# Group statistics of images 2 to 7 from averaging products on TensorE to block transpositions and sums on VectorE

## The chip, the cores and the metric

The kernel runs on the 8 cores of one Trainium2 chip. The batch of 32 images is cut into 8 times 4; the cores do not exchange anything. A time is the device time of the slowest core in microseconds (us). One core has TensorE (PE; its weight loads are listed as PEld), VectorE (DVE), ScalarE (ACT), GpSimd (POOL) and SyncE (SP), each with its own queue of instructions that it takes in order.

## The reference, cut to what matters

Two attention blocks follow each other, on `x` of shape (32, 128, 32, 32) in float32. Each begins with a group norm over the channels: 32 groups of 4 channels in the first block, 8 groups of 16 in the second.

```python
xg = x.reshape(b, GROUPS, c // GROUPS, h, w)
mean = jnp.mean(xg, axis=(2, 3, 4), keepdims=True)
var = jnp.var(xg, axis=(2, 3, 4), keepdims=True)
xn = ((xg - mean) * jax.lax.rsqrt(var + EPS)).reshape(b, c, h, w)
xn = xn * gamma[None, :, None, None] + beta[None, :, None, None]
q, k, v = x_r @ Wq.T + bq, x_r @ Wk.T + bk, x_r @ Wv.T + bv      # x_r: xn as (b, 1024, 128)
attn = softmax(einsum('bnc,bmc->bnm', q, k) * c ** -0.5)
out = einsum('bnm,bmc->bnc', attn, v) @ Wo.T + bo
x = x + out                                                       # as (b, c, h, w)
```

## The kernel before

A core treats its 4 images in both blocks as 8 pieces of work, f = 0 to 7 (f = 0 to 3 is block 0, f = 4 to 7 block 1 on the results of block 0); in this document "image f" is such a piece of work. An image lies in SBUF as 128 channels on the partitions by 1024 tokens. The program is a software pipeline written out by hand for each engine: an `opening` (image 0 and the start of image 1), and then `step(a)` for a = 1 to 8, each with 8 slots, one for each tile of 128 tokens of image a. Step 1 begins at slot 3, since the opening has its first three slots. Order within an engine is the order of the code; engines meet by semaphores alone.

A slot of TensorE is: scores of tile `slot` (six products of 512 columns as a high and low split, in one of two score banks), then transposes of four probability tiles for two blocks of keys (two groups of four 128x128, in the one bank `ps_trans`), then products of transposed probabilities with values (six of 512 columns), the last for what the slot before transposed. Between them lie the projections of image a + 1: q0, v0 and q1 at the end of slots 5 to 7 (`AT_END`), v1 at the end of slot 0 and v2 behind the scores of slot 1 of the next step. The transposes of a slot may start a group of four when VectorE's low half of the slot before is done (`trans_emptied`, lines 781 and 1043).

VectorE's slot is, in this order: what belongs to the norm, the reciprocal of the row sum of the tile before (L1035), an output half in slots 3 and 7 (L1057), low parts of projections (L999, L1017), in slot 1 the statistics (L923, L930), then the maxima of the tile (L1027) and the two low halves of the transposed probabilities (L1043). ScalarE's slot is: high parts of projections, one division of a tile of probabilities (L569), the two high halves of the transposed probabilities (L549), the exponential of the tile (L562), and in slot 3 the normalisation of the next image (L518). GpSimd divides three tiles of a step (L432), and normalises the next image (L440, L458).

The norm of image a + 1 is spread over step a. In slot 1 VectorE takes the mean and variance of every channel (`bn_stats`, `bn_aggr`). At the end of TensorE's slot 1 a product with a 128x128 matrix of group weights (`averager`) gives each channel its group's mean (`average`, L685). At the head of VectorE's slot 2, `spreads` forms the channel's variance plus its squared distance from the group mean; behind TensorE's transposes of slot 2 a second such product gives the group's variance; behind the maxima of slot 2 VectorE adds eps (`variance`, L953). GpSimd raises that to the power -0.5 (L426, one column) ahead of its first division in the step, and at the head of VectorE's slot 3 `gain_and_shift` (L962, L964) makes the factor and the offset of each channel. Step 1 does this a slot later (`late`). For image 2 statistics and mean lie in the opening.

## Time and profile before

| | |
|---|---|
| median of 3 runs | 282.68 us (282.65 to 285.85) |
| the profiled execution | 285.02 us |
| its span, slowest core | 283.2 us (the other cores 280.0 to 283.2) |
| TensorE busy | 277.1 us, 98% |
| VectorE busy | 221.2 us, 78% |
| ScalarE busy | 210.1 us, 74% |
| GpSimd busy | 71.6 us, 25% |
| averaging products (L685), all 8 images | 32 matmul records, 0.21 to 0.25 us each |
| power (L426) | 8 times 0.55 us |

The profile is of one execution, on its slowest core. The time of the run is longer than the span by what lies before the first and behind the last instruction. A float32 product appears as two matmul records, so the 16 averaging products are 32 records. Matmuls are pipelined: their durations overlap, and what a product costs is read from the distance between starts.

### The profile page before, as it was taken

The numbers are of one execution on the slowest core, as the hardware profiler recorded it, in microseconds if no ns is written. First come the engines' busy times: TensorE is split into PE (matmuls) and PEld (weight loads), VectorE is DVE, ScalarE is ACT, GpSimd is POOL, SyncE is SP. The second block draws the span as 40 slices with busy tenths as digits, with TensorE's granted clock in tenths as the row PEclk, the third lists the DMA queues.
The fourth block names the chain that finished last, engine by engine and source line by source line (L and its number), as shares of the span: only waits on it lengthen the run. The fifth ranks groups of instructions, "written<-read, shape, count | busy, mean of one in ns | idle before, by whom it ended". The sixth has DMA issues, their size and how long they took to land.

```text
span 283.2 us, 4390 instructions; the slowest of 8 cores (280.0 to 283.2 us)
## 1 busy us (share of the span) xinstructions
PE 277.1 (98%) x1553; PEld 236.1 (83%) x1553; DVE 221.2 (78%) x487; ACT 210.1 (74%) x352; POOL 71.6 (25%) x82
## 2 busy tenths in 40 slices
PE   7999999999999999999999999999999999999994
PEld 7978888888888888888888888888888888888882
DVE  2799877688897779878797888977798786977662
ACT  1458766888769886788769887698867887679741
POOL 3539500640045100640036100451006400111000
PEclk9998889999999999999999999999999999999999
DMA  6700000000000000000000000001000010000100
GB/s 172 199 1 2 0 2 1 0 2 0 1 3 0 0 0 2 0 1 2 1 0 2 0 0 2 0 0 46 33 0 2 0 74 0 2 0 2 75 37 37
DMA packets 2181, 5.00 MB, mean 18 GB/s; under 512 B 368, under 2 KB 880, under 8 KB 2160
## 3 DMA queue, kind: packets, MB, share of 16 engines
q1 hardware_dynamic: 2160, 4.73, 5.3%
q8 instruction: 12, 0.20, 0.3%
q14 instruction: 9, 0.07, 0.1%
HBM read 2.63 MB, written 2.10 MB: 17 GB/s over the span
## 4 chain that ended last, share of the span: by engine, by line
PE 95%; DVE 2%; POOL 0%; issue 0%; POOLq 0%; DVEq 0%
PE ps_trans L785 19%; PE ps_out L671 11%; PE ps_out L673 11%; PE ps_out L672 10%; PE ps_scores L755 10%; PE ps_scores L756 10%; PE ps_scores L758 10%; PE ps_front L716 5%; PE ps_scores L644 2%; PE ps_scores L785 1%; PE ps_front L672 1%; PE ps_front L673 1%; PE ps_front L671 1%; PE ps_front L685 1%; PE ps_out L716 1%
## 5 line engine op out<-in xcount | busy, mean ns | idle before, releaser
L549 ACT ACTIVATE probs_t_high<-ps_trans 128x512 fp32r<-128x512 f32 x120 | 65.2, 596 | 32.0 <-PE ps_trans L785 29.5
L1027 DVE CUSTOM_DVE_ANT_0 ps_scores<-ps_scores,row_term 128x1024 f32<-128x1024 f32 x62 | 76.1, 1228 | 10.5 <-PE ps_scores L758 9.5
L1043 DVE TENSOR_TENSOR probs_t_low<-ps_trans,probs_t_high 128x512 fp32r<-128x512 f32 x120 | 77.1, 683 | 8.2 <-ACT probs_t_high L549 7.3
L562 ACT ACTIVATE probs<-ps_scores,neg_max 128x1024 f32<-128x1024 f32 x62 | 69.5, 1120 | 3.3 <-DVE neg_max L1027 3.3
L785 PE MATMUL ps_trans<-identity,probs 128*128 128x128 f32 x480 | 62.7, 274 | 0.0
L785 PEld LDWEIGHTS ps_trans<-identity,probs 128*128 128x128 f32 x480 | 56.2, 141 | 7.3 <-issue 0.2
L671 PE MATMUL ps_out<-probs_t_high,v_high 128*128 128x512 f32 x128 | 55.9, 437 | 0.0
L673 PE MATMUL ps_out<-probs_t_high,v_low 128*128 128x512 f32 x128 | 50.5, 394 | 0.0
L672 PE MATMUL ps_out<-probs_t_low,v_high 128*128 128x512 f32 x128 | 50.4, 393 | 0.0
L755 PE MATMUL ps_scores<-hn_s_high,g_high 128*128 128x512 f32 x122 | 50.3, 412 | 0.0
L756 PE MATMUL ps_scores<-hn_s_low,g_high 128*128 128x512 f32 x122 | 48.3, 396 | 0.0
L432 POOL TENSOR_SCALAR probs<-probs,inv_sum 128x1024 f32<-128x1024 f32 x28 | 31.4, 1125 | 49.5 <-DVE inv_sum L1035 49.5
L569 ACT ACTIVATE probs<-probs,inv_sum 128x1024 f32<-128x1024 f32 x36 | 41.3, 1147 | 0.5 <-DVE inv_sum L1035 0.5
L758 PE MATMUL ps_scores<-hn_s_high,g_low 128*128 128x512 f32 x122 | 38.2, 395 | 0.0
L426 POOL TENSOR_TENSOR rstd<-var_eps,minus_half 128x1 f32<-128x1 f32 x8 | 4.5, 556 | 117.5 <-DVE var_eps L953 117.5
L673 PEld LDWEIGHTS ps_out<-probs_t_high,v_low 128*128 128x128 f32 x128 | 24.1, 188 | 5.7
L758 PEld LDWEIGHTS ps_scores<-hn_s_high,g_low 128*128 128x128 f32 x122 | 23.3, 191 | 5.2
L671 PEld LDWEIGHTS ps_out<-probs_t_high,v_high 128*128 128x128 f32 x128 | 24.3, 190 | 3.7 <-DVE probs_t_low L1043 0.5
L672 PEld LDWEIGHTS ps_out<-probs_t_low,v_high 128*128 128x128 f32 x128 | 24.4, 191 | 2.9
L756 PEld LDWEIGHTS ps_scores<-hn_s_low,g_high 128*128 128x128 f32 x122 | 23.3, 191 | 4.2
L755 PEld LDWEIGHTS ps_scores<-hn_s_high,g_high 128*128 128x128 f32 x122 | 23.3, 191 | 4.1
L458 POOL TENSOR_TENSOR hn_s_low<-hn,hn_s_high 128x512 fp32r<-128x512 f32 x15 | 19.6, 1305 | 14.9 <-ACT hn_s_high L518 14.7
(133 smaller groups left out, 283.2 us busy)
## 6 DMA issues: line engine op xcount, KB each, us to landing
image<-in_x SPq DMA_DIRECT2D x3, 512.0 KB, 8.3
out<-result SPq DMA_DIRECT2D x3, 512.0 KB, 2.9
image<-in_x SPq DMA_DIRECT2D x2, 256.0 KB, 3.2
w_raw<-in_weights SPq DMA_DIRECT2D x4, 128.0 KB, 4.6
out<-result SPq DMA_DIRECT2D x2, 256.0 KB, 2.4
column<-in_vectors SPq DMA_DIRECT2D x1, 6.0 KB, 3.5
```

The source lines that it names most:

```text
L549: act.activation(probs_t[slot % 2][HIGH][:, part], trans_banks(slot, now)[:, part], ACT.Copy) \
L562: act.activation(probs[parity][:, tile, :], scores_banks(a, tile)[:, :], ACT.Exp, scale=-1.0, bias=neg_max[parity][:, tile:tile + 1], accu ...
L569: act.activation(probs[parity][:, tile, :], probs[parity][:, tile, :], ACT.Copy, scale=inv_sum[parity][:, tile:tile + 1]).then_inc(act_div ...
L671: pe.matmul(ps, stationary[HIGH], moving[HIGH], start=start, stop=False)
L672: pe.matmul(ps, stationary[HIGH], moving[LOW], start=False, stop=False)
L673: return pe.matmul(ps, stationary[LOW], moving[HIGH], start=False, stop=stop)
L755: pe.matmul(ps, queries[HIGH], hn_split[parity][HIGH][:, keys], start=True, stop=False)
L756: pe.matmul(ps, queries[HIGH], hn_split[parity][LOW][:, keys], start=False, stop=False)
L758: mm = pe.matmul(ps, queries[LOW], hn_split[parity][HIGH][:, keys], start=False, stop=True)
L785: mm = pe.transpose(trans_banks(slot, now)[:, at:at + P], probs[parity][:, 4 * half + j, key:key + P], identity[:, :])
L1027: dve.tensor_tensor_reduce(out=banks[:, :], in0=banks[:, :], in1=row_term[parity][:, tile:tile + 1].broadcast_to([P, N]), scale=-1.0, scal ...
L1043: dve.tensor_tensor(low_part[:, part], trans_banks(slot, now)[:, part], high_part[:, part].bitcast(F32), ALU.subtract).then_inc(trans_empt ...
```

## The change

For images 2 to 7 the two averaging products are gone, and their places in the order with them (the lists `IN_OPENING`, `AT_END`, and `BEHIND_TRANSPOSES`). Images 0 and 1 keep them. In their place:

- The aggregate writes mean and variance of each channel into columns 0 and 32 of a zeroed [128, 64] buffer `gather`. VectorE transposes it in blocks of 32x32, so that the 32 channels of a quarter of the partitions lie along the columns of one row. A sum over groups of 4 or 16 columns follows, and four elementwise instructions on 32 columns: minus the mean, the distance, its square, plus the variance. All this lies in slot 1, between the aggregate and the low parts of v2; for image 2 in the opening, ahead of the maxima of tile 1.
- At the head of slot 2 VectorE sums over the groups again, where the three instructions of `spreads` were. `variance`, behind the maxima of slot 2, falls away.
- GpSimd takes the mean and adds eps (one instruction on 8 or 2 columns), and raises to the power -0.5 on 32 columns, each group's value repeated over its channels.
- At the head of slot 3 VectorE waits for that, transposes the 64 columns back, and makes gain and shift from columns 0 and 32 of the result.

GpSimd makes two more constants in the beginning. No DMA is added or moved, and SP's queue is unchanged.

```diff
 IN_OPENING = (..., (1, "v1"), (1, "v2"),
-              (2, "mean"), (1, "q1"))
+              (1, "q1"))
...
 for _f in range(2, STEPS):
-    if _f > 2:
-        AT_END[_f - 1, 1] = (_f, "mean")
-    BEHIND_TRANSPOSES[_f - 1, 2 + late(_f - 1)] = (_f, "var")
...
+            pool.memset(gather[:, :], 0.0).then_inc(consts_made, 1)
+            pool.memset(minus_halves[:, :], -0.5).then_inc(consts_made, 1)
+            pool.wait_ge(consts_made, CONSTS + 2)
...
+            def group_reciprocals(f, block):
+                groups = BLOCK // group_size(block)
+                pool.wait_ge(group_spread_sums_ready, f - 1)
+                pool.tensor_scalar(group_var[:, 0:groups], group_spread_sum[:, 0:groups], 1.0 / group_size(block),
+                                   EPS, ALU.mult, ALU.add).then_inc(group_chain, 1)
+                pool.wait_ge(group_chain, CHAIN * (f - 2) + 1)
+                pool.tensor_tensor(by_group(gather_back, 0, block), each_of_group(group_var, block),
+                                   by_group(minus_halves, 0, block), ALU.pow).then_inc(terms_ready, 1)
...
                     if after:
-                        reciprocal_spread(a + 1)
+                        group_reciprocals(a + 1, after.block)
                     divide(8 * a + first_, parity, first_)
...
                 products(0, 0, 7)
-                average("mean", 2)
                 scores(10, 1, 1, 2)
...
+            def statistics_gathered_in_rows(f):
+                if f == 2:
+                    dve.wait_ge(consts_made, CONSTS + 2)
+                dve.wait_ge(stats_chain, stats_before(f) + 2)
+                dve.bn_aggr(gather[:, 0:2 * BLOCK:BLOCK], bn[:, :]).then_inc(stats_chain, 1)
+                dve.wait_ge(stats_chain, stats_before(f) + 3)
+                dve.transpose(gathered[:, :], gather[:, :]).then_inc(statistics_gathered, 1)
+                dve.wait_ge(statistics_gathered, f - 1)
+                block = f // IMAGES
+                dve.tensor_reduce(out=group_sum[:, 0:BLOCK // group_size(block)], in_=by_group(gathered, 0, block),
+                                  op=ALU.add, axis=mybir.AxisListType.X).then_inc(group_sums_ready, 1)
+
+            def group_squares(f, block):
+                sums, means = each_of_group(group_sum, block), by_group(gathered, 0, block)
+                dve.wait_ge(group_sums_ready, f - 1)
+                dve.tensor_scalar(by_group(gather_back, 1, block), sums, -1.0 / group_size(block), 1.0, ALU.mult,
+                                   ALU.mult).then_inc(group_chain_on_dve, 1)
+                dve.wait_ge(group_chain_on_dve, DVE_CHAIN * (f - 2) + 1)
+                dve.tensor_tensor(by_group(group_off, 0, block), by_group(gather_back, 1, block), means,
+                                   ALU.add).then_inc(group_chain_on_dve, 1)
...
+                dve.tensor_tensor(by_group(group_square, 0, block), by_group(group_off, 0, block),
+                                   by_group(group_off, 0, block), ALU.mult).then_inc(group_chain_on_dve, 1)
...
+                dve.tensor_tensor(by_group(group_spread, 0, block), by_group(group_square, 0, block),
+                                   by_group(gathered, 1, block), ALU.add).then_inc(group_spreads_ready, 1)
+
+            def spread_sums(f):
+                block = f // IMAGES
+                dve.wait_ge(group_spreads_ready, f - 1)
+                dve.tensor_reduce(out=group_spread_sum[:, 0:BLOCK // group_size(block)],
+                                  in_=by_group(group_spread, 0, block), op=ALU.add, axis=mybir.AxisListType.X)
...
             def gain_and_shift(f, block):
+                inverse, mean = rstd[:, :], neg_mean[:, :]
...
+                else:
+                    dve.wait_ge(terms_ready, f - 1)
+                    dve.transpose(scattered[:, :], gather_back[:, :]).then_inc(terms_scattered, 1)
+                    dve.wait_ge(terms_scattered, f - 1)
+                    inverse, mean = scattered[:, 0:1], scattered[:, BLOCK:BLOCK + 1]
...
                 low_values("v2", 1)
-                statistics_together(2)
+                statistics_gathered_in_rows(2)
+                group_squares(2, 0)
                 maxima(9, 1, 1, 1)
                 low_probs_half(0, 7, one, 0)
-                spreads(2)
...
-                    if since == 1 and a > 1:
-                        spreads(a + 1)
+                    if since == 1:
+                        spread_sums(a + 1)
...
                     if after and slot == 1:
-                        statistics(a + 1, after)
+                        statistics_of_half(a + 1, after, 0)
+                        statistics_of_half(a + 1, after, 1)
+                        statistics_gathered_in_rows(a + 1)
+                        group_squares(a + 1, after.block)
...
-                    if since == 1:
-                        variance(a + 1)
```

## Rows read from the trace of the kernel before

**Rows 1.** Page, busy time of each engine, share of the span, instructions.

```profile
PE 277.1 (98%) x1553; PEld 236.1 (83%) x1553; DVE 221.2 (78%) x487; ACT 210.1 (74%) x352; POOL 71.6 (25%) x82
```

**Rows 2.** Page, the chain of work that ended last, by engine.

```profile
PE 95%; DVE 2%; POOL 0%; issue 0%; POOLq 0%; DVEq 0%
```

**Rows 3.** Windows: length, busy of PE, PEld, DVE, ACT, POOL, clock, DMA share, GB/s.

```profile
83.00:116.00 33.00, 32.97 (x189) 27.96 (x188) 27.26 (x60) 26.60 (x44) 7.96 (x9) 1.00 0.00 1
```

**Rows 4.** Timeline, TensorE, step 2: start, duration (us), engine, line, operation, count.

```profile
109.85 0.28 PE L685 MATMUL ps_front<-mean_var,averager 128*128 128x1 f32 x2
...
110.31 0.40 PE L756 MATMUL ps_scores<-hn_s_low,g_high 128*128 128x512 f32 x1
110.54 0.39 PE L755 MATMUL ps_scores<-hn_s_high,g_high 128*128 128x512 f32 x1
...
111.47 1.03 PE L785 MATMUL ps_trans<-identity,probs 128*128 128x128 f32 x8
...
112.48 0.48 PE L671 MATMUL ps_out<-probs_t_high,v_high 128*128 128x512 f32 x1
...
115.33 1.03 PE L785 MATMUL ps_trans<-identity,probs 128*128 128x128 f32 x8
116.12 0.48 PE L671 MATMUL ps_out<-probs_t_high,v_high 128*128 128x512 f32 x1
```

**Rows 5.** Timeline, VectorE, slot 1 of step 2.

```profile
106.84 1.28 DVE L923 BATCH_NORM_STATS2 bn<-between 128x6 f32<-128x512 f32 x2
108.26 0.21 DVE L930 BATCH_NORM_AGGREGATE mean_var<-bn 128x2 f32<-128x12 f32 x1
108.39 0.17 DVE L990 TENSOR_SCALAR row_term<-ps_front,r_bias 128x2 f32<-128x2 f32 x1
...
109.94 1.28 DVE L1043 TENSOR_TENSOR probs_t_low<-ps_trans,probs_t_high 128x512 fp32r<-128x512 f32 x2
```

**Rows 6.** Groups by form, VectorE: count, busy us, mean ns, idle before.

```profile
L1043 DVE TENSOR_TENSOR probs_t_low<-ps_trans,probs_t_high 128x512 fp32r<-128x512 f32 x120 | 77.1, 683 | 8.2 <-ACT probs_t_high L549 7.2 <-DVE var_eps L953 0.9
...
L999 DVE TENSOR_TENSOR v_low<-ps_front,v_high 128x256 fp32r<-128x256 f32 x8 | 3.3, 413 | 0.0
```

**Rows 7.** Timeline, VectorE, the opening: gain and shift of image 0.

```profile
9.07 0.16 DVE L962 TENSOR_TENSOR gain<-rstd,column 128x1 f32<-128x1 f32 x1 [0.75 <-POOL rstd L426]
9.26 0.22 DVE L964 SCALAR_TENSOR_TENSOR shift<-neg_mean,gain,column 128x1 f32<-128x1 f32 x1
```

**Rows 8.** Timeline, the last products: TensorE's weights wait for VectorE's first half.

```profile
277.12 1.29 DVE L1043 TENSOR_TENSOR probs_t_low<-ps_scores,probs_t_high 128x512 fp32r<-128x512 f32 x2 [0.97 <-ACT probs_t_high L549]
...
277.87 0.19 PEld L671 LDWEIGHTS ps_out<-probs_t_high,v_high 128*128 128x128 f32 x1 [0.47 <-DVE probs_t_low L1043]
```

**Rows 9.** Timeline, VectorE, the opening behind image 2's statistics.

```profile
38.85 1.23 DVE L1027 CUSTOM_DVE_ANT_0 ps_scores<-ps_scores,row_term 128x1024 f32<-128x1024 f32 x1 [0.67 <-PE ps_scores L758]
```

**Rows 10.** Groups by form, GpSimd.

```profile
L458 POOL TENSOR_TENSOR hn_s_low<-hn,hn_s_high 128x512 fp32r<-128x512 f32 x15 | 19.6, 1305 | 14.9 <-ACT hn_s_high L518 14.7
...
L426 POOL TENSOR_TENSOR rstd<-var_eps,minus_half 128x1 f32<-128x1 f32 x8 | 4.4, 554 | 117.6 <-DVE var_eps L953 117.6
```

**Rows 11.** Timeline, VectorE, and GpSimd's first division, slots 2 and 3 of step 2.

```profile
111.66 1.23 DVE L1027 CUSTOM_DVE_ANT_0 ps_scores<-ps_scores,row_term 128x1024 f32<-128x1024 f32 x1
...
112.81 0.15 DVE L953 TENSOR_SCALAR var_eps<-ps_front 128x1 f32<-128x1 f32 x1
113.12 1.29 DVE L1043 TENSOR_TENSOR probs_t_low<-ps_trans,probs_t_high 128x512 fp32r<-128x512 f32 x2 [0.16 <-DVE var_eps L953]
114.33 0.40 DVE L962 TENSOR_TENSOR gain<-rstd,column 128x1 f32<-128x1 f32 x1
...
113.60 1.13 POOL L432 TENSOR_SCALAR probs<-probs,inv_sum 128x1024 f32<-128x1024 f32 x1
```

**Rows 12.** Timeline, slots 4 and 5 of step 2: VectorE's low halves, TensorE's transposes.

```profile
121.16 1.29 DVE L1043 TENSOR_TENSOR probs_t_low<-ps_trans,probs_t_high 128x512 fp32r<-128x512 f32 x2 [0.68 <-ACT probs_t_high L549]
...
122.63 1.03 PE L785 MATMUL ps_trans<-identity,probs 128*128 128x128 f32 x8
```

More of the change, by code:

```diff
@@ L34 @@
 BN = 6
+BLOCK = 32
 HIGH, LOW = 0, 1
@@ L63 @@
 IN_OPENING = ((0, "qa"), (0, "v0"), (0, "q0"), (0, "q1"), (1, "mean"), (1, "var"), (0, "v1"), (0, "v2"), (1,
-              "v0"), (1, "q0"), (1, "v1"), (1, "v2"), (2, "mean"), (1, "q1"))
+              "v0"), (1, "q0"), (1, "v1"), (1, "v2"), (1, "q1"))
 BEHIND_SCORES = {}
@@ L104, in front_order @@
         for slot in range(TILES):
-            order += [at[a, slot] for at in (BEHIND_SCORES, BEHIND_TRANSPOSES, AT_END) if (a, slot) in at]
+            order += [at[a, slot] for at in (BEHIND_SCORES, AT_END) if (a, slot) in at]
     return order
@@ L162, in two_blocks @@
         mean_var = sb("mean_var", [P, 2])
+        gather = sb("gather", [P, 2 * BLOCK])
+        gathered = sb("gathered", [P, 2 * BLOCK])
+        gather_back = sb("gather_back", [P, 2 * BLOCK])
+        scattered = sb("scattered", [P, 2 * BLOCK])
+        group_sum = sb("group_sum", [P, BLOCK])
+        group_off = sb("group_off", [P, BLOCK])
+        group_square = sb("group_square", [P, BLOCK])
+        group_spread = sb("group_spread", [P, BLOCK])
+        group_spread_sum = sb("group_spread_sum", [P, BLOCK])
+        group_var = sb("group_var", [P, BLOCK])
+        minus_halves = sb("minus_halves", [P, BLOCK])
         neg_mean = sb("neg_mean", [P, 1])
@@ L212, in two_blocks @@
         rstd_ready = sem("rstd_ready")
+        statistics_gathered = sem("statistics_gathered")
+        group_sums_ready = sem("group_sums_ready")
+        group_chain = sem("group_chain")
+        group_chain_on_dve = sem("group_chain_on_dve")
+        group_spreads_ready = sem("group_spreads_ready")
+        group_spread_sums_ready = sem("group_spread_sums_ready")
+        terms_ready = sem("terms_ready")
+        terms_scattered = sem("terms_scattered")
         norm_ready = sem("norm_ready")
@@ L225, in two_blocks @@
         STATS, NORM = 6, 2
+        CHAIN, DVE_CHAIN = 1, 3
         SETUP_PE, SETUP_ACT, SETUP_DVE = 2, 2, 5
@@ L231, in wait, with stats_before, group_size, by_group @@
                 eng.wait_ge(semaphore, value)
+        def stats_before(f):
+            return STATS * min(f, 2) + 3 * max(f - 2, 0)
+        def group_size(block):
+            return C // GROUPS[block]
+        def by_group(buffer, at, block):
+            return buffer[:, at * BLOCK:(at + 1) * BLOCK].rearrange("p (g s) -> p g s", s=group_size(block))
+        def each_of_group(buffer, block):
+            size = group_size(block)
+            return buffer[:, 0:BLOCK // size].rearrange("p (g s) -> p g s", s=1).broadcast_to([P, BLOCK // size, size])
         def vector(l, name):
@@ L339, in made_before @@
             item = AT_END.get((a, slot - 1) if slot else (a - 1, TILES - 1))
-            return item if item and item[1] != "mean" else None
+            return item
         def setup_banks(l):
@@ L649, in fold_scores @@
                 if l == 1:
-                    pe.wait_ge(front_emptied, use(2, "var") + 1)
+                    pe.wait_ge(front_emptied, use(1, "q1") + 1)
                 scores_, _ = setup_banks(l)
@@ L868, in make @@
                 def make(item):
-                    if item and item[1] in ("mean", "var"):
-                        average(item[1], item[0])
-                    elif item:
+                    if item:
                         project(item[1], item[0])
@@ L882, in step @@
                             transposes(a, parity, transposed_slot, now)
-                    make(BEHIND_TRANSPOSES.get((a, slot)))
                     if has_products(slot, before, now):
```

13 lines of the change are left out of this document (8 added, 5 removed).

## The prediction, made before the changed kernel was built or run

> **What bounds the kernel now.** I read the page's busy shares first. TensorE is busy 98% of the span [rows 1]. The chain of work that ended last then runs over TensorE for 95% [rows 2]. Busy time by window says the same of the steady part: in one step (33 us, the work of one image) TensorE is busy 32.97 of 33.00 us at a granted clock of 1.00, the 2.4 GHz level [rows 3]. So two things count: what leaves TensorE's queue is saved, and any wait put into that queue is paid in full, as there is no idle time in which to make it up.
>
> The question is therefore which of TensorE's waits are nearly late. For that I read the timeline of VectorE, GpSimd, ScalarE and TensorE in step 2 (106 to 123 us). The other steps from 3 to 6 repeat it 33 us apart, so one is shown.
>
> **Removed from TensorE.** Six images lose one product for the mean and one for the variance. The mean's product starts at 109.85, and the second scores product at 110.31; without it that would be one clean spacing after 109.85. The clean spacing is 110.54 - 110.31 = 0.23, so it costs 0.46 - 0.23 = 0.23 us. With the variance's product, 112.48 - 111.47 = 1.01 us lie between the transposes and the products; without one 116.12 - 115.33 = 0.79. That is 0.22 us. Together 0.45 us an image, 2.7 us for six [rows 4].
>
> **Added to VectorE ahead of the maxima of slot 1.** Images 3 to 7 get their statistics in slot 1 of steps 2 to 6. There VectorE gets, behind the aggregate: a transposition of 64 columns, a sum, and four elementwise instructions on 32 columns, each waiting for the one before. The trace has none of these shapes. The same kind of instruction takes 683 ns on 512 columns and 413 on 256 [rows 6], a line of 1.05 ns a column on 143 ns: 0.18 us for 32 columns and 0.21 for 64. A dependent instruction begins 0.03 after its predecessor's end (9.07 + 0.16 to 9.26) [rows 7].
>
> The aggregate now begins 0.14 after the statistics' end (106.84 + 1.28 to 108.26), with a counter raised in between [rows 5]. That counter step goes, so I let it begin at 108.15 and end at 108.36. The transposition then ends at 108.60, the five others 0.21 apart at 109.65, and the next independent instruction begins 0.08 before that end, as the one behind the aggregate does now (108.39 against 108.47). It begins at 109.57 and not 108.39: VectorE is 1.18 us later. Bounds: at 0.16 each, the shortest neighbour [rows 7], it is 1.03; at 0.41 each, the 256-column row, 2.53. I take the line, since 32 columns are nearest its foot.
>
> The price of such a transposition is only on a page: the Trainium skill, VectorE: DVE Perf Modes, section on the three transpose paths, gives 311 ns for 128x128 in bf16. By that figure the sum would be 0.1 us a step more, 0.5 in all.
>
> **Who waits.** Queued behind these instructions are the maxima of slot 1 and then the low halves of its transposed probabilities, which empty the one bank of TensorE's transposes of slot 2. The second low half ends at 109.94 + 1.28 = 111.22 [rows 5]. TensorE takes 0.07 us to notice such an end (277.12 + 0.68 = 277.80, then 277.87) [rows 8], so the bank counts as free at 111.29. The second four of the transposes need it at 111.47 + 0.40 = 111.87 [rows 4], or 111.64 without the mean's product. The margin is 0.35, and 1.18 of delay makes a stall of 0.83 us. Less the 0.45 saved, each of five steps becomes 0.38 us longer, 1.9 in all. With the bounds 1.03 and 2.53 it is 0.23 and 1.73 a step.
>
> Image 2 is gathered in the opening. There VectorE sits idle 0.67 us ahead of the second maxima behind the new instructions [rows 9], and three small instructions for the mean go as well. I cost the delay at nothing; if that cover were gone it would be at most the 0.83 of the other images. Its two products save 0.45. So far: +1.9 - 0.45 = +1.45 us.
>
> **Slots 2 and 3: the power.** In slot 2 one sum takes the place of three small instructions, and the step that added eps goes to GpSimd. GpSimd then raises 32 columns to the power, where it had one. VectorE waits for that at the head of slot 3, and behind that wait stand reciprocals, an output half and the maxima of slot 3.
>
> When is it wanted? The sum of slot 2 ends near 112.6 (low halves 1.18 later, plus 0.18). I give 0.4 us to GpSimd's notice and its step on 8 or 2 columns, under the 0.55 of the one-column power [rows 10], so the power begins at 113.0. VectorE's maxima of slot 2 move from 111.66 to about 112.75, behind the later exponential, and the 2.67 us from there to the gain (114.33) lose 0.31 for the eps step and the counter behind it (112.81 to 113.12). VectorE is at the transposition at 115.1 and at the gain at 115.35 [rows 11].
>
> There is a second condition. The gain's instruction takes 0.16 us with GpSimd idle [rows 7], but 0.40 here: it ends at 114.73, just when GpSimd's division does (113.60 + 1.13) [rows 11]. That is what the Trainium skill, SBUF — State Buffer, section SBUF: two separate sides, calls an exclusive lock: a VectorE instruction with two SBUF inputs and a GpSimd instruction hold the shared ports for a whole instruction. The trace agrees. The division follows the power at once, so the gain ends the wait at 113.0 + power + 1.13, and VectorE loses time from a power of 1.22 us on. What then has room is the transposes of slot 5: their bank's second low half ends at 121.16 + 1.29, noticed at 122.52, and is wanted at 122.63 + 0.40 [rows 12], 0.51 now and 0.89 with TensorE 0.38 later. Of that the gain's delay without any wait (end at 115.51 instead of 114.73) takes 0.78. From a power of 1.22 + 0.11 = 1.33 us on, each step pays the excess.
>
> **What the power costs** is the one large unknown. One column takes 0.554 us [rows 10]. At 512 columns a subtraction of two inputs takes 1305 ns, 2.55 a column. If further columns stream like that, 32 cost 0.63 us; if each pays the whole 0.554 again, 17.7. Neither row is nearer, so I take the middle by ratio, 38 ns a column: 0.554 + 31 x 0.038 = 1.72 us. The excess is 0.39 a step, 1.95 over five. Image 2's power starts a slot's head earlier against its gain and is costed at nothing.
>
> By a rule of the Trainium skill, GPSIMD Engine Reference, section 3.1, an elementwise instruction of two inputs takes about 2.6 cycles an element. That would leave the power at its lower end and the sum at +1.45, so 284.1 us. The one-column row shows that a power costs more than an addition to begin with, so I do not take it for the power.
>
> **The sum.** +1.45 + 1.95 = +3.4 us. The profiled execution took 285.02 (span 283.2 and 1.8 around it), so it would come to 288.4. The median of the runs shown is 282.68, 2.3 less; the change in the steps is the same there, which gives 286.1 us.
>
> **Rivals.** Each with its time on the median.
> 1. *The power pays per column* (slower). The place is the head of slot 3; 2% (5.65 us) is passed from a power of 1.45 + 5 x (P - 1.33) = 5.65, P = 2.17 us. At 5 us it is +19.8, 302.5. For it: one column already costs 0.554. Against it: GpSimd's other instructions run 512 or 1024 columns in 1.1 to 1.3 us [rows 10, 11], and part of the 0.554 must be start-up. Chance 0.38.
> 2. *VectorE's small instructions are dear* (slower). At 0.41 each the stall is 2.18 a step: 5 x 1.73 - 0.45 = +8.2, 290.9. For it: transposition and sum are not in the trace. Against it: every short row on VectorE is under 0.25. Chance 0.06.
> 3. *The delay is hidden* and only the products' removal is seen: -2.7, 280.0. It needs a smaller VectorE chain than any row allows (under 0.35 us), or a later start of TensorE's transposes. Chance 0.07.
> 4. Faster by over 2% would need twice what the products cost. Chance 0.02.
>
> **Chances and range.** My forecast has 0.47; its own range is 283.4 (0.23 a step, no excess) to 288.3. It and rival 3 lie within 2%: 0.54. Rivals 1 and 2 are slower: 0.44. Two per cent is about what a measurement of this kernel can tell from no change. The range of 8 in 10 leaves 0.07 below 282 (most of rivals 3 and 4) and about 0.13 above 312, where the power exceeds 6.9 us.
>
> **What would show it.** Right: no products of line 685 after image 1; in slot 2 of steps 2 to 6 TensorE's second four transposes wait about 0.8 us for VectorE's low halves; the maxima of slot 1 start about 1.2 us later against the statistics. The power's duration on GpSimd decides the rest: near 0.6 us means 284, 1.7 means 286, and 5 us shows as a wait of VectorE for GpSimd at the head of slot 3 and 302.5 us. Wrong would be a TensorE that stays without idle time in slot 2, or one that waits somewhere other than in slots 2 and 5.

## The result, and the profile after

The changed kernel takes 317.67 us (median of 4 runs, 317.13 to 320.63) where the kernel before takes 282.66: a ratio of 1.1233, 95% interval 1.1144 to 1.1322. That is 35 us slower. The prediction of 286.1 us was wrong, and the time lies above the 312 us at which its range ends. In many executions, those of the kernel before among them, one or two cores are some 3.5 us longer than the others at an unchanged clock, and the times and ratios contain this; so where a few microseconds matter, the median of the spans of all cores is given as well.

The page of the changed kernel: busy times, TensorE's granted clock in 40 slices, the chain that ended last by engine, and the group of the power.

```profile
PE 286.6 (91%) x1529; PEld 238.6 (76%) x1529; DVE 230.5 (73%) x511; ACT 211.8 (67%) x352; POOL 102.0 (32%) x90
...
PEclk9999999999879999699997999969999599999999
...
PE 64%; DVE 20%; POOL 11%; issue 3%; ACT 2%; POOLq 0%; DVEq 0%; ACTq 0%
...
L477 POOL TENSOR_TENSOR gather_back<-group_var,minus_halves 128x32 f32<-128x32 f32 x6 | 32.6, 5432 | 0.5
```

Three things differ from the page of before [rows 1, 2, 10]. TensorE executes 24 records fewer, yet is "busy" 9.5 us longer: it ran slower, and the clock row shows a dip once a step. The last chain no longer runs over TensorE alone: VectorE has 20% and GpSimd 11% of it, where they had 2% and 0%. And one power on 32 columns takes 5.43 us, against 0.554 for one column [rows 10] and the 1.72 that the prediction put in.

What TensorE waited for (the view of waits: us in total, times, longest):

```profile
PE ps_out L723 <- DVE between L1148: 11.2, 3, 3.8
PE ps_out L723 <- DVE result L1148: 7.5, 2, 3.8
PE ps_trans L837 <- DVE probs_t_low L1134: 4.7, 6, 1.1
```

The products wait five times 3.8 us for VectorE's output half, which empties their bank. The transposes wait six times for the low halves: once in the opening, and once in slot 2 of each of five steps.

One step shows how. (The rows ahead of the prediction, 106 to 123 us, and those here are of the second of the five steps 2 to 6: the five aggregates of the kernel before start at 75.26, 108.26, 141.27, 174.28 and 207.30. By the code's counting it is step 3, which the prediction and some expectations call step 2; the sums don't depend on it.) VectorE from slot 1 to slot 3 (timeline: start, duration, engine, line, operation):

```profile
111.94 1.28 DVE L971 BATCH_NORM_STATS2 bn<-between 128x6 f32<-128x512 f32 x2
113.25 0.21 DVE L991 BATCH_NORM_AGGREGATE gather<-bn 128x2 f32<-128x12 f32 x1
113.50 0.24 DVE L993 STREAM_TRANSPOSE gathered<-gather 128x64 f32<-128x64 f32 x1
...
114.67 0.19 DVE L1012 TENSOR_TENSOR group_spread<-group_square,gathered 128x32 f32<-128x32 f32 x1
114.78 0.21 DVE L1081 TENSOR_SCALAR row_term<-ps_front,r_bias 128x2 f32<-128x2 f32 x1
...
116.38 1.28 DVE L1134 TENSOR_TENSOR probs_t_low<-ps_trans,probs_t_high 128x512 fp32r<-128x512 f32 x2
...
123.58 0.24 DVE L1050 STREAM_TRANSPOSE scattered<-gather_back 128x64 f32<-128x64 f32 x1 [3.24 <-POOL gather_back L477]
123.86 0.90 DVE L1053 TENSOR_TENSOR gain<-scattered,column 128x1 f32<-128x1 f32 x1
...
125.01 0.73 DVE L1148 SCALAR_TENSOR_TENSOR between<-ps_out,b_out,image 128x512 f32<-128x512 f32 x1
```

GpSimd in the same stretch (timeline):

```profile
118.12 5.43 POOL L477 TENSOR_TENSOR gather_back<-group_var,minus_halves 128x32 f32<-128x32 f32 x1
123.64 1.12 POOL L484 TENSOR_SCALAR probs<-probs,inv_sum 128x1024 f32<-128x1024 f32 x1
```

TensorE (timeline):

```profile
115.88 0.62 PE L810 MATMUL ps_scores<-hn_s_high,g_low 128*128 128x512 f32 x2
117.21 1.16 PE L837 MATMUL ps_trans<-identity,probs 128*128 128x128 f32 x8 [0.71 <-DVE probs_t_low L1134]
118.13 0.48 PE L723 MATMUL ps_out<-probs_t_high,v_high 128*128 128x512 f32 x1
...
120.99 1.03 PE L837 MATMUL ps_trans<-identity,probs 128*128 128x128 f32 x8
125.79 0.80 PE L723 MATMUL ps_out<-probs_t_high,v_high 128*128 128x512 f32 x1 [3.77 <-DVE between L1148]
126.38 0.63 PE L724 MATMUL ps_out<-probs_t_low,v_high 128*128 128x512 f32 x1
...
132.32 0.48 PE L723 MATMUL ps_out<-probs_t_high,v_high 128*128 128x512 f32 x1
```

Three losses are to be read here, in the order of time.

- **Slot 2.** The instruction behind the new ones starts 1.56 us after the statistics' end (114.78 against 111.94 + 1.28), where it took 0.27 (108.39 against 106.84 + 1.28 [rows 5]): VectorE is 1.29 us later. TensorE's transposes begin 1.33 us after the last pair of scores, instead of 0.47 (from 111.00 to 111.47 in the trace of before), and its products 0.92 after them instead of the clean 0.79 of [rows 4]. The stall is 0.86 + 0.13 = 0.99 us.
- **Slot 3.** The power ends at 123.55, and the transposition back begins then. The gain ends at 123.86 + 0.90 = 124.76, which is when GpSimd's division ends (123.64 + 1.12). The output half follows at 125.01 and ends at 125.74; the products start at 125.79, 4.80 us after the transposes instead of 0.79. The loss is 4.01 us.
- **Behind it.** The matmuls are then 0.43 us apart instead of 0.23, until 132.32. From these products to those of slot 4 it takes 6.53 us. On core 4, where the clock holds in this step (below), it takes 3.66. The loss is 2.87 us.

The clock by stretches (windows as in [rows 3], step 3):

```profile
115.00:122.00 7.00, 6.29 (x35) 4.81 (x33) 5.31 (x11) 4.10 (x8) 4.08 (x2) 1.00 0.00 0
122.00:125.80 3.80, 0.03 (x2) 0.01 (x1) 2.15 (x6) 0.77 (x2) 3.34 (x3) 0.92 0.00 0
125.80:132.30 6.50, 6.50 (x20) 5.28 (x21) 3.42 (x6) 3.72 (x6) 4.11 (x5) 0.52 0.00 0
132.30:138.00 5.70, 5.70 (x32) 4.78 (x31) 4.20 (x9) 4.24 (x8) 0.34 (x1) 1.00 0.00 1
```

TensorE does 0.03 us of work in 3.80 us, and in the 6.5 us behind that its clock is granted at 0.52, near the 1.2 GHz level. It is back at 2.4 GHz from 132.3 on.

Less the two products that are gone (0.42 a step, measured in the last experiment), the sum is 0.99 + 4.01 + 2.87 - 0.42 = 7.45 us over the 33.00 of before. The aggregates of this step and the next start at 113.25 and 153.70, 40.45 apart: 7.45 more.

### The profile page after: what moved, and what is told of

It reads as the page before. It is cut to its first block, busy times and chain, and to the rows that moved or that the text cites. A ratio compares the mean times of both kernels' runs of the same rounds, so it can differ in the third digit from the quotient of the medians.

```text
span 315.7 us, 4346 instructions; the slowest of 8 cores (306.9 to 315.7 us)
## 1 busy us (share of the span) xinstructions
PE 286.6 (91%) x1529; PEld 238.6 (76%) x1529; DVE 230.5 (73%) x511; ACT 211.8 (67%) x352; POOL 102.0 (32%) x90
## 4 chain that ended last, share of the span: by engine, by line
PE 64%; DVE 20%; POOL 11%; issue 3%; ACT 2%; POOLq 0%; DVEq 0%; ACTq 0%
PE ps_trans L837 11%; POOL gather_back L477 10%; PE ps_out L723 9%; PE ps_out L725 8%; PE ps_out L724 8%; PE ps_scores L807 6%; PE ps_scores L808 6%; PE ps_scores L810 6%; DVE ps_scores L1118 3%; PE ps_front L768 3%; DVE probs_t_low L1134 3%; DVE bn L971 2%; DVE v_low L1090 2%; DVE gain L1053 2%; PE ps_scores L696 2%
## 5 line engine op out<-in xcount | busy, mean ns | idle before, releaser
L723 PE MATMUL ps_out<-probs_t_high,v_high 128*128 128x512 f32 x128 | 58.5, 457 | 18.8 <-DVE between L1148 11.2
L837 PE MATMUL ps_trans<-identity,probs 128*128 128x128 f32 x480 | 63.9, 276 | 4.7 <-DVE probs_t_low L1134 4.7
L725 PE MATMUL ps_out<-probs_t_high,v_low 128*128 128x512 f32 x128 | 52.8, 412 | 0.0
L724 PE MATMUL ps_out<-probs_t_low,v_high 128*128 128x512 f32 x128 | 52.6, 411 | 0.0
L808 PE MATMUL ps_scores<-hn_s_low,g_high 128*128 128x512 f32 x122 | 49.8, 409 | 0.0
L810 PE MATMUL ps_scores<-hn_s_high,g_low 128*128 128x512 f32 x122 | 39.4, 405 | 0.0
L474 POOL TENSOR_SCALAR group_var<-group_spread_sum 128x2 f32<-128x2 f32 (+1 forms) x6 | 1.2, 195 | 102.7 <-DVE group_spread_sum L1019 102.7
L477 POOL TENSOR_TENSOR gather_back<-group_var,minus_halves 128x32 f32<-128x32 f32 x6 | 32.6, 5432 | 0.5
L725 PEld LDWEIGHTS ps_out<-probs_t_high,v_low 128*128 128x128 f32 x128 | 25.5, 199 | 6.2
L724 PEld LDWEIGHTS ps_out<-probs_t_low,v_high 128*128 128x128 f32 x128 | 25.7, 201 | 3.2
```

The lines of the kernel that those rows point to most:

```text
L477: pool.tensor_tensor(by_group(gather_back, 0, block), each_of_group(group_var, block), by_group(minus_halves, 0, block), ALU.pow).then_inc ...
L723: pe.matmul(ps, stationary[HIGH], moving[HIGH], start=start, stop=False)
L724: pe.matmul(ps, stationary[HIGH], moving[LOW], start=False, stop=False)
L725: return pe.matmul(ps, stationary[LOW], moving[HIGH], start=False, stop=stop)
L808: pe.matmul(ps, queries[HIGH], hn_split[parity][LOW][:, keys], start=False, stop=False)
L810: mm = pe.matmul(ps, queries[LOW], hn_split[parity][HIGH][:, keys], start=False, stop=True)
```

## The experiments

A ratio is taken against runs of the kernel before on the same chip in the same session; so it is the ratio that counts, not the median divided by 282.66.

**The three parts, each alone on the kernel before.** The first two add a part; the third measures the products.

The power on 32 equal columns, of which only the first is used:

```diff
-        rstd = sb("rstd", [P, 1])
+        rstd = sb("rstd", [P, 32])
...
-                pool.tensor_tensor(rstd[:, :], var_eps[:, :], minus_half[:, :], ALU.pow).then_inc(rstd_ready, 1)
+                columns = 1 if f < 2 else 32
+                pool.tensor_tensor(rstd[:, 0:columns], var_eps[:, :].broadcast_to([P, columns]),
+                                   minus_half[:, 0:columns], ALU.pow).then_inc(rstd_ready, 1)
```

> The kernel before with one change: for images 2 to 7 the power is taken on 32 columns of the same value instead of one, and the gain reads the first. All averaging products, VectorE's old steps and their places stay. Theory (the width of the power alone makes the loss): the power ends about 118.5 us instead of 113.6 in step 2, VectorE waits some 4 us at the gain, TensorE's products of slot 3 wait about 4.5 to 5 us for the output half behind it, and the clock falls behind that on some cores: five steps of 7 to 8 us, 315 to 323 us. Rival (the loss comes from the transpositions, sums and elementwise steps on VectorE): under 288 us.

Measured: ratio 1.1234 (1.1125 to 1.1344). Its waits:

```profile
PE ps_out L673 <- DVE between L1059: 12.0, 3, 4.0
PE ps_out L673 <- DVE result L1059: 8.0, 2, 4.0
```

With one instruction widened and nothing else of the change, the whole slowdown is there, with the same wait at the same place. Its power takes 5434 ns, and the mean clock of its cores is between 0.95 and 0.97.

The chain of small VectorE instructions, on scratch tiles, in slot 1 of steps 2 to 6 (six instructions, two shown):

```diff
                     if after and slot == 1:
                         statistics(a + 1, after)
+                        if a > 1:
+                            small_chain(a + 1)
...
+                dve.transpose(two_[:, :], one[:, :]).then_inc(scratch_chain, 1)
+                dve.wait_ge(scratch_chain, done + 1)
+                dve.tensor_reduce(out=sums[:, 0:8], in_=groups(two_, 0), op=ALU.add,
+                                  axis=mybir.AxisListType.X).then_inc(scratch_chain, 1)
```

> The kernel before, averaging products, one-column power and all, with nothing added but a chain of six small dependent VectorE instructions on scratch tiles in slot 1 of steps 2 to 6, in the forms and at the place where the change puts its own. The theory of the slot-2 stall says that the delay of VectorE alone makes it: the maxima of slot 1 begin about 1.3 us later, the second low half ends at 111.22 + 1.3 = 112.5, and TensorE's second four transposes of slot 2, which the kernel before wants at 111.87, wait about 0.7 us. Five steps make 3.5 us: ratio 1.012 (1.008 to 1.016). The rival says that the wait comes from somewhere else in the change (the gathered tiles, GpSimd's added step, the products that are gone) and that VectorE has room for the chain: ratio 1.000, no wait of the transposes.

Measured: ratio 1.0133 (1.0064 to 1.0203). Its step is 33.81 us (aggregates at 106.55 and 140.36), 0.80 more than the 33.01 between the aggregates of before. The size is as expected and the place only in part (timeline of TensorE, slots 1 and 2 of step 3):

```profile
107.92 0.40 PE L676 MATMUL ps_out<-probs_t_high,v_low 128*128 128x512 f32 x1
108.59 0.35 PE L688 MATMUL ps_front<-mean_var,averager 128*128 128x1 f32 x2 [0.28 <-DVE v_low L1025]
108.81 0.48 PE L758 MATMUL ps_scores<-hn_s_high,g_high 128*128 128x512 f32 x1
...
110.34 1.16 PE L788 MATMUL ps_trans<-identity,probs 128*128 128x128 f32 x8
```

Of the 0.80 us, 0.44 are paid by the product for the mean, 0.67 us behind its predecessor instead of 0.23: it waits for the bank that VectorE's low parts of v2 empty behind the chain. In the changed kernel that product is gone, and the transposes pay. Either way a VectorE that is 1.2 to 1.3 us late in slot 1 costs a step 0.8 to 1.0 us, and nothing else of the change is needed for it.

The averaging products of images 2 to 7, issued twice:

```diff
+                if f > 1:
+                    pe.matmul(bank(f, what)[:, 0:1], averager[block][:, :], source, start=True, stop=True)
```

> The kernel before with each averaging product of images 2 to 7 issued twice, the second over the first, so the result is the same. Theory (a product costs TensorE what the distances between starts show, 0.23 and 0.22 us, and nothing hides it): 6 x 0.45 = 2.7 us more, ratio 1.010 (1.006 to 1.013). Rival (such a product of one column fits beside its neighbours): no difference, ratio 1.000 to 1.003.

Measured: ratio 1.0068 (1.0023 to 1.0114), which is 1.9 us for twelve products. The median core takes 282.95 us where it took 280.2, so 2.75 us or 0.23 a product. The trace agrees: the second product starts at 108.21 and the scores behind it at 108.43, so 0.22 us, and a step is 33.46 us (aggregates at 106.47 and 139.93), 0.45 more than before. The predicted 0.23 and 0.22 stand.

The parts together, 1.1234 x 1.0133 / 1.0068 = 1.131, lie within the interval of the change.

**The power taken out of the changed kernel.** First a multiplication in its place (the factor of the norm is then another number), then the power on only the 8 or 2 columns that differ, with a copy to 32 behind it:

```diff
-                                   by_group(minus_halves, 0, block), ALU.pow).then_inc(terms_ready, 1)
+                                   by_group(minus_halves, 0, block), ALU.mult).then_inc(terms_ready, 1)
```

> The changed kernel with one change: GpSimd multiplies the 32 columns where it raised them to the power, so the factor of the norm of images 2 to 7 is another number; every instruction keeps its place, shape and waits. Theory (the power is the cost): the power's 5.43 us become about 0.2, VectorE no longer waits at the head of slot 3, TensorE's wait of 3.8 us in slot 3 and the low clock behind it go. What is left is the wait of slot 2, 0.71 us and some 0.15 of a broken pair, less 0.45 saved: +0.4 a step, five steps +2.0, and image 2 about +0.7: 285 us (283.5 to 287). Rival (VectorE's added instructions are the main cost, the power stands beside them): over 300 us, with TensorE's waits of slot 3 still there.

```diff
-                pool.tensor_tensor(by_group(gather_back, 0, block), each_of_group(group_var, block),
-                                   by_group(minus_halves, 0, block), ALU.pow).then_inc(terms_ready, 1)
+                pool.tensor_tensor(group_rstd[:, 0:groups], group_var[:, 0:groups], minus_halves[:, 0:groups],
+                                   ALU.pow).then_inc(group_chain, 1)
+                pool.wait_ge(group_chain, CHAIN * (f - 2) + 2)
+                pool.tensor_scalar(by_group(gather_back, 0, block), each_of_group(group_rstd, block), 1.0, 1.0,
+                                   ALU.mult, ALU.mult).then_inc(terms_ready, 1)
```

> The changed kernel with the power taken on one column a group (8 columns in block 0, 2 in block 1), and one more GpSimd instruction that copies each result over its group's columns; the computation is complete. Theory (the power pays per column, (5.43 - 0.55) / 31 = 0.157 us each): power 0.55 + 7 x 0.157 = 1.65 us on 8 columns and 0.71 on 2, the copy 0.2. VectorE reaches the head of slot 3 about 2.2 us after the power's start, so it waits little or not in either block; the time is that of the multiplication instead of the power plus at most 1 us: 285 to 287 us. Rival (the power costs the same 5.4 us whatever the columns, its form or its code being slow): no change, 317 us.

Measured: ratios 1.0133 (1.0024 to 1.0243) and 1.0172 (1.0042 to 1.0302). In the kernel with the multiplication the products' wait is gone and the wait of slot 2 stays (waits of TensorE):

```profile
PE ps_trans L837 <- DVE probs_t_low L1134: 4.6, 6, 1.1
```

GpSimd's groups by form in the kernel with the narrow power give the price by columns:

```profile
L478 POOL TENSOR_TENSOR group_rstd<-group_var,minus_halves 128x8 f32<-128x8 f32 x2 | 3.3, 1660 | 0.2
L478 POOL TENSOR_TENSOR group_rstd<-group_var,minus_halves 128x2 f32<-128x2 f32 x4 | 2.8, 712 | 0.3
```

One column 554 ns [rows 10], two 712, eight 1660, thirty-two 5432: 157 ns a column between any two of them. The multiplication of the same shape takes 241 ns, so it is the power and not the shape or the repeated operand. What remains without the power is the stall of slot 2: a step of 33.56 us with the multiplication (aggregates at 107.33 and 140.89), against 33.00 + 0.99 - 0.42 = 33.57. With the narrow power the steps with 2 columns are as long (33.57); that with 8 columns is 34.05, as the products of its slot 3 start 1.27 us after the transposes (86.21 against 84.94) instead of 0.79. VectorE no longer waits for the power there, but its gain takes 0.68 us (84.50 to 85.18) beside GpSimd's division behind the power (84.04 to 85.17).

**Is the clock a loss of its own?** Fifteen products into a free bank keep TensorE at work while the changed kernel waits in slot 3:

```diff
+                    if after and a > 1 and slot == 3:
+                        wait(pe, front_emptied, emptied_before(a + 1, "q0"))
+                        for _ in range(15):
+                            pe.matmul(ps_front[:, 0:HALF], g_t[after.block][HIGH][:, 0:C],
+                                      hn_split[parity][HIGH][:, 0:HALF], start=True, stop=True)
                     if has_products(slot, before, now):
                         products(a, parity, slot)
```

> The changed kernel with 15 additional products of 512 columns on TensorE in slot 3 of steps 2 to 6, behind the transposes and ahead of the products that wait; they write a free bank that nothing reads. At 0.23 us each they take 3.45 of the 4.0 us from the transposes' end to the products. Theory (a part of the loss is TensorE's clock, which falls to 1.2 GHz behind the idle time and makes the next 26 or so matmuls take 0.43 instead of 0.23 us, about 3 us a step on cores where it falls): the granted clock stays at 1.00, the idle time shrinks to some 0.5 us, and the time falls by 10 to 15 us, to 303 to 308 us. Rival (the loss is the wait alone): 317 us, no change.

Measured: ratio 1.0896 (1.0782 to 1.1009), a clock of 0.997 to 1.0 on every core, spans of 304.0 to 305.1 us where the change had up to 315.7 (timeline of TensorE, slot 3 of step 3):

```profile
120.14 3.74 PE L935 MATMUL ps_front<-hn_s_high,g_t_high 128*128 128x512 f32 x15
124.17 0.50 PE L723 MATMUL ps_out<-probs_t_high,v_high 128*128 128x512 f32 x1 [0.29 <-DVE between L1153]
124.51 0.39 PE L724 MATMUL ps_out<-probs_t_low,v_high 128*128 128x512 f32 x1
```

More work makes the kernel 10 us faster. The wait for VectorE still ends at the same point of the step, 12.55 us after the aggregate (111.62) where the changed kernel has 12.54; only the clock behind it is another. The changed kernel itself has a control. Its cores 4 and 7 (spans and granted clock):

```profile
core 4: 306.9 us, clock 0.987
...
core 7: 315.7 us, clock 0.951
```

Core 4 in steps 3 and 6 (timeline of TensorE):

```profile
123.36 0.50 PE L723 MATMUL ps_out<-probs_t_high,v_high 128*128 128x512 f32 x1 [3.77 <-DVE between L1148]
123.70 0.39 PE L724 MATMUL ps_out<-probs_t_low,v_high 128*128 128x512 f32 x1
...
237.73 0.79 PE L723 MATMUL ps_out<-probs_t_high,v_high 128*128 128x512 f32 x1 [3.77 <-DVE result L1148]
238.32 0.63 PE L724 MATMUL ps_out<-probs_t_low,v_high 128*128 128x512 f32 x1
```

The wait is 3.77 us each time. In step 3 the matmuls behind it follow at full pace, in step 6 the next seven at half of it. Core 4 keeps its pace in steps 2 to 4 and takes 37.5 to 37.6 us from aggregate to aggregate, as core 2 of the filled kernel does. Core 7 loses it in the same three steps and takes 39.9, 40.5 and 39.1: 6.7 of the 8.8 us between the two spans. On all 8 cores the clock fell behind 34 of the 40 such waits of this execution, and the loss is not always the 2.87 us of the step shown; in these three steps core 7 is 2.35, 2.84 and 1.50 us longer than core 4. What decides whether and for how long the clock falls stays open.

**Which wait in slot 3 is the nearer one?** Only the order of VectorE at the head of slot 3 is changed: the output half comes first, then the wait for the power (still 32 columns).

```diff
+                    if before and slot == 3:
+                        output(0, a - 1, before)
                     if since == 2:
                         gain_and_shift(a + 1, after.block)
...
-                    if before and slot in (3, 7):
-                        output(slot // 4, a - 1, before)
+                    if before and slot == 7:
+                        output(1, a - 1, before)
```

> The changed kernel with one change of order: at the head of VectorE's slot 3 the output half stands ahead of the wait for the power and the gain, not behind them. The power stays at 32 columns and 5.43 us. Theory (what TensorE misses in slot 3 is the output bank, which VectorE empties behind its wait for the power): the products of slot 3 start at once, scores of slot 4 too, and TensorE now waits in front of the transposes of slot 4 for the low halves of slot 3, about 2.4 us where it was 3.8: at least 5 x 1.4 = 7 us less, 310 us; if the clock does not fall behind the shorter wait, some 15 more, 296 us. Rival (TensorE waits in slot 3 for the exponential or the transposed probabilities behind the late maxima, not for the output bank): 315 to 318 us, with the wait at the same place.

Measured: ratio 1.0824 (1.0733 to 1.0915), clock 0.959 to 0.981. The products no longer wait; the transposes of the next slot do (timeline of TensorE, slot 4 of step 3):

```profile
128.23 1.78 PE L837 MATMUL ps_trans<-identity,probs 128*128 128x128 f32 x8 [2.07 <-DVE probs_t_low L1134]
129.67 0.78 PE L723 MATMUL ps_out<-probs_t_high,v_high 128*128 128x512 f32 x1
```

So the output half behind the gain was the nearer wait. With it out of the way the power still costs more than 2 us at the next, and the clock still falls, now behind a wait of 2.07 us (the products are 0.43 us apart). The time is 1.0824 x 282.66 = 306 us, some 12 less than that of the change, where at least 7 had been expected.

**Can the stall of slot 2 be moved away?** The narrow power, and in addition the gathered chain of slot 1 behind the low halves of that slot:

```diff
-                        statistics_gathered_in_rows(a + 1)
-                        group_squares(a + 1, after.block)
...
                     if has_transposes(slot, before, now):
                         low_probs(a, slot, now)
+                    if after and slot == 1 and a > 1:
+                        statistics_gathered_in_rows(a + 1)
+                        group_squares(a + 1, after.block)
```

> The changed kernel with the power on 8 or 2 columns and a copy by GpSimd (as in the second run), and the gathered chain of slot 1 moved behind the low halves of that slot. If the chain's place ahead of the maxima makes the wait of the transposes in slot 2, that wait goes. The chain and the sum of slot 2 then stand ahead of the maxima of slot 2 instead, so some of the delay comes back at the transposes of slot 3. Expected between both: ratio 1.005 (0.992 to 1.015) against 1.017 of the second run; 0.991 if no wait comes back (only the products' 2.7 us saved), 1.017 if it comes back whole.

Measured: ratio 1.0156 (1.0092 to 1.0221), outside what was expected. The wait of the transposes is gone from the steps, as forecast, but it came back whole (waits of TensorE):

```profile
PE ps_out L727 <- DVE between L1152: 2.7, 3, 1.4
...
PE ps_out L727 <- DVE result L1152: 1.3, 2, 0.7
PE ps_trans L841 <- DVE probs_t_low L1138: 1.1, 1, 1.1
```

And not at the transposes of slot 3, as I had written, but at the products, once more through the output half: in step 3 they start 1.71 us after the transposes (116.00 against 114.29) instead of 0.79. In neither of the two places tried does a block of 1.3 us in VectorE's queue cost nothing.

**A version that answers to all three.** Narrow power; the chain taken apart, one small instruction at a time between VectorE's long ones of slots 1 to 4; the output half of slot 3 ahead of most of the norm's work there; gain and shift at the end of slot 3's work, ahead of slot 4's reciprocal; GpSimd's first division ahead of its power; the two normalisations of ScalarE in slot 4. VectorE's part of the edit:

```diff
-                    if since == 1:
-                        spread_sums(a + 1)
-                    if since == 2:
-                        gain_and_shift(a + 1, after.block)
+                    if since == 1 and a > 1:
+                        group_mean(a + 1, of_block)
+                    if after and slot == 4:
+                        gain_and_shift(a + 1, of_block)
+                    if after and slot == 3 and a > 1:
+                        group_spread_of(a + 1, of_block)
+                    if before and slot == 3:
+                        output(0, a - 1, before)
...
-                        group_squares(a + 1, after.block)
+                        aggregated(a + 1)
...
-                        low(name, f)
+                        row_terms(name, f)
+                        if after:
+                            in_rows(a + 1)
+                        low_values(name, f)
+                        if after:
+                            sums_of_groups(a + 1, of_block)
```

> A version without averaging products for images 2 to 7 and the whole computation: the power on 8 or 2 columns with a copy behind it; the transposition and first sum interleaved with the low parts of v2 in slot 1, the mean, distance and square between the other instructions of slot 2, the last elementwise step and the second sum in slot 3 with the output half ahead of them, gain and shift at the head of slot 4, ScalarE's normalisation in slot 4 ahead of its transposed probabilities, GpSimd's first division ahead of the power; for image 2 the gathered steps stand in the opening where VectorE waits 1.7 us for ScalarE. Theory (the VectorE work itself is cheap, its place ahead of the maxima of slot 1 is what costs 0.7 us a step): maxima of slot 1 only 0.2 us later, inside the margin of 0.35; no waits of TensorE in slots 2 to 5 above 0.1 us; the saved products show: 2.7 us less than before, ratio 0.990 (0.986 to 0.997). Rival (the added VectorE time is paid wherever it stands): ratio 1.00 to 1.02.

Measured: 279.88 us (279.68 to 280.43, 6 runs), ratio 0.9856 (0.9808 to 0.9904), just below the 0.986 that the expectation ended at: faster than both kernels, than the one before by less than 2%. VectorE in slot 1 of step 3 (timeline):

```profile
103.82 1.28 DVE L977 BATCH_NORM_STATS2 bn<-between 128x6 f32<-128x512 f32 x2
105.13 0.21 DVE L1010 BATCH_NORM_AGGREGATE gather<-bn 128x2 f32<-128x12 f32 x1
105.26 0.17 DVE L1129 TENSOR_SCALAR row_term<-ps_front,r_bias 128x2 f32<-128x2 f32 x1
105.38 0.25 DVE L1015 STREAM_TRANSPOSE gathered<-gather 128x64 f32<-128x64 f32 x1
...
105.94 1.23 DVE L1166 CUSTOM_DVE_ANT_0 ps_scores<-ps_scores,row_term 128x1024 f32<-128x1024 f32 x1
```

The maxima start 0.84 us after the statistics' end. In the kernel before they start 0.68 after it (108.80 against 108.12), in the changed kernel, with the chain in one block, 2.02 (115.24 against 113.22). TensorE has no wait but the 1.9 us at its very beginning, and a step is 32.58 us (aggregates at 105.13 and 137.71): 0.42 under the 33.00 of before, which is the price of the two products. Six images at 0.42 make 2.5 us, and the median core is 2.6 us shorter (277.6 against 280.2). The 4.1 us that the ratio gives contain the longer single cores of the kernel before; in this version no core of the six executions is so much longer. The edits of this version were not run one by one, so what each gives is not shown.

## Why the prediction was wrong

**Right, by its own steps.** The products: 0.45 us an image predicted, 0.44 by their spacing and 0.42 by the step of the placed version. VectorE's delay in slot 1: 1.18 predicted, 1.29 measured (the transposition took 0.24 us where the line gave 0.21). The remark that every short row on VectorE is under 0.25 passed over the gain's 0.40 [rows 11]; the new rows did stay under it. The stall in slot 2: 0.83 predicted, 0.99 measured, at the place named. The power's start: 113.0 predicted, 4.85 after the aggregate expected at 108.15; measured 118.12, 4.87 after 113.25. The gain that ends with GpSimd's division was there again, 0.16 us without a division [rows 7] and 0.90 with one. That is what the Trainium skill, SBUF — State Buffer, section SBUF: two separate sides, says of the exclusive lock, and the trace agrees: both end at 124.76.

**The step that failed: "I take the middle by ratio, 38 ns a column: 0.554 + 31 x 0.038 = 1.72 us".** A column costs 157 ns, and the power took 5.43 us. Between two ends 28 times apart I chose the middle by ratio because neither row was nearer. But the row of the streaming subtraction was a row of another operation: the only row of the same operation was at 554 ns for one column, and nothing in the trace said how much of that was start-up. The runs have 157 ns a column for the power, where the trace of before has 2.55 for a subtraction [rows 10]. The Trainium skill, GPSIMD Engine Reference, section 3.1, gives some 2.6 cycles an element for two inputs; the power of this kernel does not follow it. The mechanism was written down as rival 1, with a chance of 0.38 and the wait at the head of slot 3, and it is what happened.

**What rival 1 lacked.** With 5.43 us its own formula gives 286.1 - 1.95 + 5 x (5.43 - 1.33) = 304.7 us. The kernel with the clock kept up comes to 1.0896 x 282.66 = 308.0 us (304.8 to 311.2), and the change to 317.7. Two things are missing: what follows a wait, which is the second step that failed, and a term that was put at nothing.

- The clock. The prediction counted a wait at its length. Behind a wait of 3.8 us TensorE ran near 1.2 GHz for up to 6.5 us, which costs up to another 2.87 us a step and about 10 us in all (317.7 against 308.0; spans 315.7 against 305.1). It stood in no term and no rival, and it is why the time lies beyond 312.
- The opening. Image 2's delay was costed "at nothing", behind VectorE's idle 0.67 us at 38.85. TensorE's transposes waited 1.14 us there (at 36.69): that idle time lies behind the low halves that TensorE needed, not ahead of them. Nor was 0.67 us of cover usual. Core 7 of the profiled execution ran this stretch at a granted clock of 0.81 (windows of before, columns as in [rows 3]), and on core 2, at 1.00 there, the same maxima wait 0.20 us (timeline of VectorE):

```profile
33.00:39.00 6.00, 6.00 (x30) 5.14 (x28) 4.84 (x17) 4.49 (x8) 2.51 (x3) 0.81 0.00 0
...
36.48 1.23 DVE L1027 CUSTOM_DVE_ANT_0 ps_scores<-ps_scores,row_term 128x1024 f32<-128x1024 f32 x1 [0.20 <-PE ps_scores L758]
```

One step was wrong and hardly moved the sum. I let the excess fall on the transposes of slot 5, from a power of 1.33 us on. The nearer wait is that of the products of slot 3 for the output half, which I listed behind the wait and then did not follow to TensorE. In the changed kernel they were due at 120.99 + 0.79 = 121.78 and started at 125.79 with a power of 5.43: they pay from 1.42 us on. That the two bounds lie 0.09 apart is chance. The text had named "one that waits somewhere other than in slots 2 and 5" as a sign against it, and that sign appeared.

## What to carry to other kernels

Price an operation by a row of the same operation, not by the streaming rate of another; where the trace has it at one width only, keep the width (here the power on the 2 or 8 columns that differ, and a copy to 32 behind it). Follow every instruction behind a new wait to the buffer it empties, and look first at the nearest. Where the bounding engine is put into a wait like those here (2.1 and 3.8 us), allow for what its clock loses behind the wait (here up to 2.9 us each). Where a chain of small dependent instructions must go into a full queue, try them one by one between the long ones, as the last version did.

## What the runs showed of the hardware that was not expected

- GpSimd's power costs 157 ns a column on top of about 0.40 us (0.55, 0.71, 1.66 and 5.43 us on 1, 2, 8 and 32 columns), where a multiplication on 32 columns takes 0.24 us.
- The same wait of 3.7 to 3.8 us was followed by a TensorE clock near 1.2 GHz in 34 of 40 cases (8 cores, 5 steps), and not in the first three of core 4; 8.8 us lie between the spans of cores 4 and 7 of one execution.
- Not only the gain waits for GpSimd's divisions. In the opening a small step of one tensor input (L1003) took 0.66 us instead of 0.18, from 33.53 to 34.19, while the last of three divisions on GpSimd ran to 34.15. In the five later steps, with no division beside it, its mean is the 0.18.
- Small VectorE instructions that depend on each other start 0.22 to 0.25 us apart, and an independent one between two of them fits into the gap: in the last version aggregate and transposition start 0.25 apart with the row term between them (105.13, 105.26, 105.38), in the changed kernel 0.25 apart with nothing between them (113.25, 113.50).
